# Window scores on 64-row tiles, root seeds and the norm's scale on ScalarE, and new orders of the engines' queues

**Trace summary.** One profiled execution on the slowest core, in us unless ns is written; L12 is line 12 of the kernel. 1 busy time (PEld: TensorE's weight loads), 2 busy tenths in 40 slices (PEclk: granted clock), 3 DMA queues, 4 the chain that ended last, 5 costly groups with the idle time before them and its releaser, 6 DMA issues.

```text
span 1778.4 us, 53112 instructions
## 1 busy us (share of the span) xinstructions
PE 1708.9 (96%) x20416; PEld 1355.0 (76%) x20416; DVE 1512.6 (85%) x2297; ACT 1350.4 (76%) x2689; POOL 1355.7 (76%) x2035
## 2 busy tenths in 40 slices
PE   7999968999999999999999999999999999999986
PEld 5666646888888888788888788887888888888864
DVE  5666648999999999999999999999899999999973
ACT  6777846787777777787777788787777887777763
POOL 6767658878788787778878787878878787887850
PEclk9999989999999999999999999999999999999996
DMA  3567706465865646765566656558464666656462
GB/s 115 184 234 262 254 10 159 107 148 120 223 141 132 145 107 139 213 143 139 123 147 191 152 123 146 124 127 236 112 161 104 149 177 168 147 117 146 109 152 63
DMA packets 101340, 264.54 MB, mean 149 GB/s; under 512 B 26720, under 2 KB 34912, under 8 KB 101088
## 3 DMA queue, kind: packets, MB, share of 16 engines
q1 hardware_dynamic: 101088, 261.13, 57.8%
HBM read 45.02 MB, written 27.26 MB: 41 GB/s over the span
## 4 chain that ended last, share of the span: by engine, by line
PE 81%; issue 2%; DVE 1%; ACT 1%; POOL 1%; POOLq 0%; ACTq 0%; DVEq 0%
PE ps L1462 12%; PE ps L1497 10%; PE ps L1479 10%; PE ps L1464 10%; PE ps L1463 10%; PE ps L1518 9%; PE ps L1568 7%; PE ps L1507 5%; PE ps L1579 3%; PE ps L1492 2%; PE ps L1537 1%; PE ps L1545 1%; DVE rot L1136 1%; PE ps L1554 1%; PE ps L1529 1%
## 5 line engine op out<-in xcount | busy, mean ns | idle before, releaser
L1136 DVE TENSOR_TENSOR rot<-ps,rope_l 128x1024 f32<-128x1024 f32 x384 | 461.8, 1213 | 100.9 <-ACT sq L1283 84.8
L1031 POOL TENSOR_TENSOR rot<-rot 128x512 f32<-128x512 f32 x384 | 485.8, 1288 | 31.5 <-DVE rot L1136 31.5
L1293 ACT ACTIVATE un<-ps 128x512 f32<-128x512 f32 x384 | 224.6, 598 | 237.9 <-PE ps L1464 229.8
L1462 PE MATMUL ps<-w_t,xs_hi 128*128 128x512 f32 x768 | 374.9, 488 | 12.5 <-DVE rot L1136 7.6
L1072 POOL TENSOR_TENSOR rot<-rot,rnorm 128x1024 f32<-128x1024 f32 x192 | 365.5, 1904 | 21.3
L1464 PE MATMUL ps<-w_t,xs_lo 128*128 128x512 f32 x768 | 304.7, 397 | 0.0
L1463 PE MATMUL ps<-w_t,xs_hi 128*128 128x512 f32 x768 | 303.6, 395 | 0.0
L1283 ACT ACTIVATE sq<-ps 128x512 f32<-128x512 f32 x384 | 229.1, 597 | 34.6 <-PE ps L1464 20.1
L1311 ACT ACTIVATE kT<-ps 64x512 f32<-64x512 f32 x384 | 226.3, 589 | 23.7 <-PE ps L1479 20.3
L1479 PE MATMUL ps<-ident_s,rot 128*128 128x128 f32 x1536 | 234.8, 275 | 8.6 <-ACT kT L1311 3.4
L1112 DVE TENSOR_REDUCE ssum<-sq 128x16 f32<-128x1024 f32 x192 | 232.5, 1211 | 9.8 <-ACT sq L1283 9.8
(11 more groups left out here) (121 smaller groups left out, 3093.2 us busy)
## 6 DMA issues: line engine op xcount, KB each, us to landing
vk<-un SPq DMA_DIRECT2D x1440, 128.0 KB, 2.3
w_t<-weights_dram SPq DMA_DIRECT2D x48, 512.0 KB, 6.9
weights_dram<-u_split SPq DMA_DIRECT2D x12, 1024.0 KB, 5.1
weights_dram<-qk_split SPq DMA_DIRECT2D x24, 512.0 KB, 4.0
raw<-wqk_dram SPq DMA_DIRECT2D x24, 256.0 KB, 4.9
wvt_s<-wvt_dram SPq DMA_DIRECT2D x12, 256.0 KB, 4.3
wo_s<-wo_dram SPq DMA_DIRECT2D x12, 256.0 KB, 4.7
w_s<-w_dram SPq DMA_DIRECT2D x6, 341.0 KB, 3.8
```

What stands on the lines that cost most here:

```text
L1031: last = G.tensor_tensor(cos[:, :, s, :], cos[:, :, s, :], sin[:, :, 1 - s, :], ALU.add)
L1136: V.tensor_tensor(dst, src[:, None, :, :].broadcast_to([P, 2, H // 2, D]), tab[:, :, None, :].broadcast_to([P, 2, H // 2, D]), ALU.mult).t ...
L1462: M.matmul(bank, x_hi, w_t[:, j, 0, :], start=True, stop=False)
```

**Old kernel.**

| | before |
|---|---|
| time, median of 3 runs (lowest, highest) | 1781.34 us (1781.17, 1782.97) |
| profiled execution: its own time | 1780.26 us |
| profiled execution: span | 1778.4 us |
| mean granted TensorE clock, share of full speed | 0.986 |
| TensorE busy | 1708.9 us, 96% of the span |
| TensorE weight loads busy | 1355.0 us, 76% |
| VectorE busy | 1512.6 us, 85% |
| ScalarE busy | 1350.4 us, 76% |
| GpSimd busy | 1355.7 us, 76% |
| chain that ended last, TensorE's share | 81% |

**Reference program.**

```python
for i in range(DEPTH):                                   # 6
    x = attn_layer(shift_tokens(x), Wqkv[i], q_scale[i], k_scale[i], Wo[i]) + x
    x = ffn_layer(shift_tokens(x), ln_g[i], ln_b[i], W1[i], b1[i], W2[i], b2[i]) + x

# attn_layer: 16 heads of 64, windows of 32 queries on 64 keys (own window and the one before)
q = l2norm(q) * qs;  k = l2norm(k) * ksc                 # t / max(norm(t), 1e-12)
q = q * cos * scale + rotate_half(q) * sin * scale       # rotary
k = k * cos * inv   + rotate_half(k) * sin * inv
sim = einsum('bhwie,bhwje->bhwij', bq, bk2) * 8.0
sim = where(mask, -finfo.max, sim)
out = einsum('bhwij,bhwje->bhwie', softmax(sim, -1), bv2)
return out @ Wo
# ffn_layer
xn = (x - mu) / sqrt(var + 1e-05) * g + bln
a, gate = split(xn @ W1 + b1, 2, -1)
return a * gelu(gate, approximate=False) @ W2 + b2
```

**Modification.** The scores of each head become a product of their own on 64 rows and 64 columns, with the two heads of a pair on the upper and the lower 64 rows of the array and in different PSUM banks; the mask products stay. `kT` loses its zero halves, and its eviction becomes one instruction in place of two. The probabilities are written back into the order of pairs by `soft_scale`. The root's seed moves from VectorE to ScalarE's exponential, its clamp to GpSimd, and two Newton steps of another form replace three. The scale and shift of the feed-forward's norm move from VectorE to ScalarE. The orders of all engines' queues, of the banks and of the weight loads are new; those of TensorE and VectorE are shown.

```diff
-RSQRT_SEED = 1597463007.0
-ROOT_SCALE = (1.0, 4.0, 256.0, 8192.0)
+ROOT_SLOPE = -0.5 * math.log(2.0) / 2 ** 23
+ROOT_SHIFT = 0.5 * math.log(2.0) * (127.0 - 0.043036)
+ROOT_STEPS = (1.0 + 1.0 / 6000.0, 1.0)
...
-        kT = sb("kT", [P, 2, PAIRS, WIN + T])
+        kT = sb("kT", [P, PAIRS, WIN + T])
...
-                    G.memset(kT[:, 0, :, :], 0.0)
-                    G.memset(kT[:, 1, :, :], 0.0)
+                    G.memset(kT[:, :, 0:WIN], 0.0)
...
+                def clamp(u, t):
+                    if not live(u):
+                        return
+                    n = index(u)
+                    pool.wait_ge(ss_d.sem, ss_d.at(n, 2 * t + 1))
+                    G.tensor_scalar(ssum[:, t, :], ssum[:, t, :], 1e-24, None, ALU.max).then_inc(cl_g.sem, 1)
 
                 def norms(u, t):
 
-
-                    if not live(u):
-                        return
-                    n = index(u)
-                    pool.wait_ge(seed_d.sem, seed_d.at(n, t))
+                    if not live(u):
+                        return
+                    n = index(u)
+                    pool.wait_ge(seed_a.sem, seed_a.at(n, t))
                     y, s = rnorm[:, t, :], ssum[:, t, :]
-                    for i in range(3):
-                        at = 12 * t + 4 * i
+                    for i, c in enumerate(ROOT_STEPS):
+                        at = 8 * t + 4 * i
                         if i > 0:
                             pool.wait_ge(newton_g.sem, newton_g.at(n, at - 1))
-                        G.tensor_tensor(newton[:, :], y, y, ALU.mult).then_inc(newton_g.sem, 1)
+                        G.tensor_tensor(newton[:, :], y, s, ALU.mult).then_inc(newton_g.sem, 1)
                         pool.wait_ge(newton_g.sem, newton_g.at(n, at))
-                        G.tensor_tensor(newton[:, :], newton[:, :], s, ALU.mult).then_inc(newton_g.sem, 1)
+                        G.tensor_tensor(newton[:, :], newton[:, :], y, ALU.mult).then_inc(newton_g.sem, 1)
                         pool.wait_ge(newton_g.sem, newton_g.at(n, at + 1))
-                        G.tensor_tensor(newton[:, :], thrice[:, i, :], newton[:, :], ALU.subtract).then_inc(newton_g.sem, 1)
+                        G.tensor_scalar(newton[:, :], newton[:, :], -0.5 * c, 1.5 * c, ALU.mult, ALU.add).then_inc(newton_g.sem, 1)
                         pool.wait_ge(newton_g.sem, newton_g.at(n, at + 2))
                         G.tensor_tensor(y, y, newton[:, :], ALU.mult).then_inc(newton_g.sem, 1)
...
-                def seed(u, t):
-                    if not live(u):
-                        return
-                    n = index(u)
-                    dve.wait_ge(ss_d.sem, ss_d.at(n, 2 * t + 1))
-                    V.tensor_scalar(ssum[:, t, :], ssum[:, t, :], 1e-24, None, ALU.max).then_inc(cl_d.sem, 1)
-                    dve.wait_ge(cl_d.sem, cl_d.at(n, t))
-                    V.tensor_scalar(rnorm[:, t, :].bitcast(I32), ssum[:, t, :].bitcast(I32), -0.5, RSQRT_SEED,
-                                    ALU.mult, ALU.add).then_inc(seed_d.sem, 1)
...
-                    V.tensor_tensor(prob[:, t, :].rearrange("p (h k) -> p h k", h=H), tile_scores(t),
-                                    linv[:, t, :, None].broadcast_to([P, H, 2 * WIN]), ALU.mult).then_inc(pn_d.sem, 1)
+                    pairs = prob[:, t, :].rearrange("p (a hp k) -> p hp a k", hp=2, a=PAIRS)
+                    inv = linv[:, t, :].rearrange("p (hp a) -> p hp a", hp=2)[:, :, :, None].broadcast_to([P, 2, PAIRS, 2 * WIN])
+                    V.tensor_tensor(pairs, tile_scores(t).rearrange("p (hp a) k -> p hp a k", hp=2), inv, ALU.mult).then_inc(pn_d.sem, 1)
...
-                    V.tensor_scalar(xg[:, :], xg[:, :], cur[:, u[1] % 2, 0:1], cur[:, u[1] % 2, 1:2], ALU.mult, ALU.add).then_inc(xh_d.sem, 1)
...
                 def step(m, s):
-                    after, u, before, last = ((m, s + k) for k in (1, 0, -1, -2))
+                    after, u, before, last, oldest = ((m, s + k) for k in (1, 0, -1, -2, -3))
+                    rope(u, 0, 1, 0)
+                    rope(u, 0, 1, 1)
+                    soft_sum(before, 0)
+                    feed_4(oldest)
+                    soft_top(before, 1)
+                    feed_1(last)
+                    soft_shift(before, 1)
+                    feed_2(last)
+                    soft_scale(before, 0)
+                    rope(u, 1, 0, 0)
+                    feed_3(last)
+                    rope(u, 1, 0, 1)
+                    sums(u, 1, 0)
+                    feed_norm(last)
+                    sums(u, 1, 1)
+                    rope(u, 1, 1, 0)
                     rope(u, 1, 1, 1)
-                    soft_scale(before, 1)
+                    soft_sum(before, 1)
                     feed_hidden(last, 0)
                     soft_top(u, 0)
+                    soft_scale(before, 1)
                     soft_shift(u, 0)
                     rope(after, 0, 0, 0)
                     feed_hidden(last, 1)
                     rope(after, 0, 0, 1)
                     sums(after, 0, 0)
                     feed_hidden(last, 2)
-                    rope(after, 0, 1, 0)
                     sums(after, 0, 1)
-                    seed(after, 0)
-                    rope(after, 0, 1, 1)
-                    soft_sum(u, 0)
-                    feed_4(last)
-                    soft_scale(u, 0)
-                    soft_top(u, 1)
-                    feed_1(before)
-                    soft_shift(u, 1)
-                    feed_2(before)
-                    rope(after, 1, 0, 0)
-                    rope(after, 1, 0, 1)
-                    feed_3(before)
-                    sums(after, 1, 0)
-                    rope(after, 1, 1, 0)
-                    sums(after, 1, 1)
-                    feed_norm(before)
-                    seed(after, 1)
-                    soft_sum(u, 1)
...
-                        for hp in range(2):
-                            rows = slice(64 * hp, 64 * hp + 64)
-                            last = S.activation(kT[rows, hp, pairs, WIN + t * P:WIN + (t + 1) * P], src[rows], ACT.Copy)
+                        last = S.activation(kT[:, pairs, WIN + t * P:WIN + (t + 1) * P], src, ACT.Copy)
...
+                def root_seed(u, t):
+                    if not live(u):
+                        return
+                    n = index(u)
+                    act.wait_ge(cl_g.sem, cl_g.at(n, t))
+                    S.activation(rnorm[:, t, :], ssum[:, t, :].bitcast(I32), ACT.Exp, bias=root_shift[:, 0:1], scale=ROOT_SLOPE).then_inc(seed_a.sem, 1)
...
+                def feed_scale(u):
+                    if not live(u):
+                        return
+                    n, col = index(u), cur[:, u[1] % 2, :]
+                    act.wait_ge(xg_d.sem, xg_d.at(n))
+                    act.wait_ge(cur_a.sem, cur_a.at(n))
+                    S.activation(xg[:, :], xg[:, :], ACT.Identity, scale=col[:, 0:1], bias=col[:, 1:2]).then_inc(xh_a.sem, 1)
...
                     for a in range(PAIRS):
                         for k in range(4):
                             w = 4 * t + k
-                            out_s = ps[32 * k:32 * k + 32, SO[t] + a // 4, (a % 4) * P:(a % 4 + 1) * P]
-                            last = M.matmul(out_s, qT[:, par, a, 32 * w:32 * w + 32], kT[:, :, a, 32 * w:32 * w + 64],
-                                            start=False, stop=a % 4 == 3)
+                            for hp in range(2):
+                                rows = slice(64 * hp, 64 * hp + 64)
+                                out_s = ps[32 * k:32 * k + 32, SO[t] + hp, a * 2 * WIN:(a + 1) * 2 * WIN]
+                                last = M.matmul(out_s, qT[rows, par, a, 32 * w:32 * w + 32], kT[rows, a, 32 * w:32 * w + 64],
+                                                start=False, stop=a == PAIRS - 1)
                     last.then_inc(sc_p.sem, 1)
...
                     after, u, before, last = ((m, s + k) for k in (1, 0, -1, -2))
                     feed_mean(last)
+                    proj(u, 1, 0)
+                    transpose_qk(u, 0, 0, 0)
                     proj(u, 1, 1)
+                    feed_var(last)
                     transpose_qk(u, 0, 0, 1)
                     transpose_p(before, 0)
-                    feed_var(last)
                     proj(u, 1, 2)
+                    feed_turn(last)
+                    proj(u, 1, 3)
                     transpose_qk(u, 0, 1, 0)
-                    proj(u, 1, 3)
-                    feed_turn(last)
                     values(before, 0)
                     transpose_qk(u, 0, 1, 1)
+                    feed_w1(last, 0)
                     proj(u, 1, 6)
-                    feed_w1(last, 0)
                     scores(u, 0)
+                    proj(u, 1, 7)
                     proj(u, 0, 7)
-                    proj(u, 1, 7)
                     feed_w1(last, 1)
-                    proj(after, 1, 4)
                     proj(after, 0, 0)
```

(95 more changed lines are left out.)

**Effect.** Run time went down by 1.6%.

The changed kernel took 1750.97 us as the median of four runs (1750.62 to 1756.11), beside 1781.69 us for the kernel before. The ratio is 0.9838, with a 95% interval of 0.9821 to 0.9855. The forecast was 1755 us.

What follows compares the result with a forecast made beforehand. The prediction took TensorE to bound the kernel, with the score block on its chain of waits. It counted 26 us, about a third of the 80 us by the overlap ratio, giving 1755 us, range 1715 to 1905 us.

Steps and rivals of the forecast that it cites:

- TensorE sets the pace: Middle of the units: TensorE busy 198.81 of 200 us at the full granted clock, VectorE next with 184.27.
- The score block: Scores on TensorE: 1.89 to 1.06 us per block by the 0.56 ratio, 80 us in all; a third, 26 us, counted.
- The way to the slower side: Score block's issue stays at 0.030 us: up to 181 us more, near 1960 us; at 0.024 us, 1900; slower 0.44.
- The rest lies off the path: VectorE and GpSimd relief, shorter key eviction: at most part of the 1.19 us in 200 that TensorE stood idle.
- The sum: Whole kernel: 26 us counted from the score blocks, predicted time 1755 us.

**Why the prediction was right, and where it was not.**

**The main cause.** The kernel became 30.7 us faster because the score blocks on TensorE (a block is the scores of one tile of 128 tokens, 96 in all) became shorter: they are busy for 153.6 us in place of 187.6, 34.0 us less, and TensorE sets the pace. They are shorter because the two heads of a pair lie on different halves of the array's rows and their records overlap where neighbours in the queue alternate between the halves. With both heads on the same 64 rows, and nothing else altered, a block grew from 1.60 to 2.09 us and the kernel took 1795.0 us; with all records of one half before those of the other it grew to 1.91 us and the kernel took 1779.9 us, no faster than before.

**TensorE sets the pace: right.** It is busy for 199.37 of 200 us in a stretch of the middle, and each change of the block's length came out in the time nearly in full: 47 us by the blocks against 44 measured with both heads on one half, and 30 against 29 with one half after the other, in one run each.

**The score block: right in kind, too small in size.** The prediction took the ratio of 0.56 from products on 64 rows in the first stage, which gave 80 us, and counted a third of it, 26 us, for fear of the issue rate. The blocks gave 34.0 us. The full ratio was far too good: the blocks came down to 0.82 of what they were (153.6 of 187.6), and what the overlap gives, records on both halves against records on one half, is 1.60 to 2.09, or 0.77. So a discount was right, but the third was read from no row, and that it came near is partly luck. The issue rate that was feared behind it is refuted below; the shortest blocks take 1.41 us, counted to the next matmul, and what keeps them from going under it isn't shown.

**The way to the slower side: refuted.** The prediction gave a chance of 0.44 to a slower kernel, mainly in case the 128 pairs of load and matmul of a block could not be issued closer than the 0.030 us of the old block. They run at 0.011 us where the halves alternate, and at 0.016 us (2.09 over 128) even on one half.

The Trainium skill, "TensorE: Matmul & The Clock Gate", section "Back-to-back issue gap", puts start to start at about 25 ns for up to 64 columns. The trace disagrees for these records, which alternate over eight places of the array: 1.42 us for 128 is 11 ns.

The same page of the Trainium skill, section "The mechanism", says that loads are pulled ahead of running matmuls when they go to other rows. The trace agrees in direction, with 1.60 us for neighbours on different halves against 1.91 and 2.09.

**The rest lies off the path: this step missed.** The prediction said that the new orders and the work taken from VectorE and GpSimd could at most take away a part of the 1.19 us in 200 that TensorE stood idle. Two runs show that the rest matters, in both directions. With the scores alone changed the kernel took 1766.48 us, so the rest brings 15.5 us more. It brings them not by a shorter unit (29.84 us with the scores alone, 29.83 to 30.08 with everything, where TensorE doesn't stop) but mainly because the dense score blocks bring a new idle time on TensorE, with no engine to wait for: 29.9 us between 340 and 1560 us with the scores alone, 12.9 us with the rest. Of the 20.8 us between the spans of the two profiled executions, TensorE's idle time makes 17.2. And with all but the scores changed the kernel took 1825.6 us, since in the new order TensorE waits 1.04 us in each unit for the evictions of the old keys (39.6 us in that stretch). The new orders fit the new keys, which need half as many evictions.

**The sum.** The prediction's 26 us were a too small term for the blocks, against a new idle time that its sum did not have at all. Over the whole span TensorE's work fell by 32.7 us and its idle time grew by 3.4; the span fell by 29.3. Two errors partly met, and that the time came out 4 us from the forecast of 1755 us is partly luck.

**What stays open.** Why TensorE stands idle with nothing shown to wait for isn't settled. It isn't in the main the traffic of the value copies: with an eighth of their bytes, which leaves seven of eight pairs of heads without values, the changed kernel took 1750.24 us, and its trace kept 14.9 us of this idle time.

The traces point to a late supply of instructions. The queue that brings them moved 212 packets of 16 KB in place of 164. Between 340 and 1560 us each of the 15 stops of the changed kernel ended 1.2 to 1.7 us after such a packet had landed, although packets come 6.9 us apart in the median. A packet moved from 1032.70 to 1033.79 us, for instance, and TensorE stood from 1033.41 to 1035.17 us. The same holds for 22 of 23 stops with the scores alone (1.2 to 2.0 us), and for all 37 in the two kernels with light copies (1.2 to 1.7 us). An estimate from the counts: 48 more packets for 12,288 more records of loads and matmuls make 64 bytes a record and 256 records a packet, as many as a score block uses up in 1.41 us at best. Where the blocks are slower, the idle time is smaller than the 12.9 us of the changed kernel: 5.8 us in the same stretch with one half after the other, 7.3 us with both heads on one half, and none with the old scores in the new order. But no run changed the supply alone, so this cause isn't shown.

Nor was it tried which of the orders, the roots and the norm's scale makes this idle time smaller, or why the second block of a unit is longer than the first. With both heads on one half, both blocks took 1.99 us, counted to the next matmul.

**What to carry to other kernels.**

Where a product with zeros in half its rows serves two heads, two products on the upper and the lower rows can be cheaper although there are twice as many, if neighbours in the queue lie on different halves; here the whole block fell to 0.82 of its time, and records on both halves cost 0.77 of those on one. Price such a block with its own overlap, and then look for what the doubled instruction count does next to it. An order of queues made for one shape of the work can cost more than it gives when another shape is put under it (44 us with the old scores, against 15.5 us gained with the new), so parts of a bundled change are tried in both surroundings before one is called neutral.

**What the runs showed of the hardware.**

A stop of TensorE can cost more than its length. With the scores alone changed, a stop of 2.56 us at 963.77 us was followed by a granted clock of 0.50, that is 1.2 GHz of the two levels of 1.2 and 2.4 GHz, and the projections' records took 0.63 us. The busy time in stretches (PEclk is the column behind the five engines), and the timeline of TensorE:

```profile
963.00:966.30 3.30, 0.77 (x4) 0.34 (x3) 1.84 (x2) 0.54 (x1) 3.30 (x3) 0.92 1.03 412
966.30:968.00 1.70, 1.67 (x4) 1.41 (x5) 0.00 (x0) 0.02 (x1) 1.62 (x2) 0.50 1.07 352
```

```profile
966.33 0.76 PE L1460 MATMUL ps<-w_t,xs_hi 128*128 128x512 f32 x1 [2.56 <-issue]
966.89 0.63 PE L1461 MATMUL ps<-w_t,xs_hi 128*128 128x512 f32 x1
...
969.78 0.40 PE L1461 MATMUL ps<-w_t,xs_hi 128*128 128x512 f32 x1
```

By 969.78 us a record took 0.40 us again. In the same execution a stop of 2.59 us at 1455.28 us was followed by 0.50 as well; after one of 2.23 us at 472.84 us the clock stayed at 1.00.
